# Last rank product moved ahead of its neighbours, 34 expert pairs in pass 1, and additions of eight tiles inside pass 2

## Chip, core and metric

One core of one Trainium2 chip runs the whole kernel. The metric is device time in microseconds (us) from launch to end, the median of several runs. All times inside the kernel are those of one profiled execution, counted from its first instruction.

## What is computed

Two transformer blocks on 2 x 1024 tokens of width 128. The first is attention with 16 heads and normalised queries and keys, beside a gated network whose operands are quantised to FP4 blocks. The second is linear attention with 4 heads, beside a mixture of experts. The change lies in the second:

```python
xn = _layernorm(x)
x = x + _L1_attn_ref(xn, ...) + _L1_ffn_ref(xn, ...)

# _L1_ffn_ref, T = 2048 tokens, 160 experts, 8 of them per token
probs = sigmoid(x @ router_w.T + expert_bias)
top_w, top_idx = top_k(probs, 8)
top_w = top_w / (sum(top_w) + 1e-9) * 2.5
combine = zeros((T, 160)).at[arange(T)[:, None], top_idx].set(top_w)
h1 = silu(einsum('th,eih->eti', x, w_gate))
routed = einsum('eti,ehi->th', h1 * combine.T[:, :, None], w_down)
shared = silu(x @ w_gate_shared.T) @ w_down_shared.T
```

## The kernel before

The 2048 tokens are 16 tiles of 128. The mixture is computed in two ways at once. The last five tiles (11 to 15) go the dense way: each of 160 experts, taken as 80 pairs, is applied to all their tokens, and the product is weighted by the token's combine weight, zero for most. The first eleven (`NS = 11`) go the sparse way: each token's row is scattered to a slot of its expert, blocks of four slot tiles (42 blocks, `NBT`) are computed, and the results are gathered back and added with their weights.

The dense way is cut in two passes. A pair has two chunks (`DC = 2`) of 384 and 256 tokens, and a chunk takes a product `gate` (L1904), ScalarE's SiLU (L790), VectorE's multiplication `weigh` (L1334) and a product `down` (L1911). `NP1` pairs are done in pass 1 (chunks 0 to `G1`), then comes the sparse stage, then pass 2 (chunks `G1` to `G2`). With 30 pairs in pass 1, pass 2 has 100 chunks. In pass 1 the weights of all pairs are transposed too (`weights_T`, L1831, 34 of 40 groups, spread evenly by `weights_at`, L303), and VectorE evaluates the slot table and weights.

**Before pass 1** the router runs, with the order of every engine written out by hand:

- TensorE: `route(r)` (L1710, L1711) makes the logits of two tiles. `rank(r)` (L1727) makes the ranks of the chosen tokens of tile pair r in bank 7: a first product (L1735), then 2r products of the earlier tiles (L1737), then three of its own (L1739 to L1741), and behind them two products (L1743) that add the pair to the total in bank 6. `last_rank` (L1745) completes that total with tile 10. `x_T(g)` (L1692, L1700) makes eight transposes. `k_T`, `q_T`, `v_tiles`, `exp_T`, `context`, `mix_w`, `shared_gate` and `attn_shared` belong to the attention and the shared expert; `combine_T(i)` transposes the dense tiles' combine weights.
- ScalarE: `probabilities(r)` (L683) is the sigmoid of `route(r)`. `ranks(r)` (L703) copies ranks from the banks; `ranks(5)` copies `less` too, the counts per expert. `exp_k(b)` (L729) is the exponential of the keys, `v1`, `q1`, `exp_T` are evictions (L581).
- VectorE: `choose_slots(r)` takes the top eight of a pair of tiles, six times. Then come `k_max(0)` (L1236), `first_slots` (L1247, waits for `less`), `rows(0)` (row numbers of tiles 0 to 3), `k_max(1)`, and `choose(0..2)` (combine weights of the dense tiles), and after the context `rows(1)` (tiles 4 to 10).
- GpSimd: 88 scatters of 128 rows each (L546), tile by tile and in order, those of tiles 0 to 3 after `rows(0)`, the rest after `rows(1)`.

SyncE issues the other transfers in one queue: weights (L399), combine weights of each pair (L404), and, once all scatters have landed, at iteration `G1 - 11`, the first four input loads (L408), each of a block. TensorE's first transposes of inputs (L1943) stand at chunk `G1 - 4`.

**After the sparse stage** GpSimd waits for the last stores of outputs and issues 88 gathers (L572), eight per tile, into six buffers (`YSLOTS`). VectorE adds them in `add_routed(t, k0)` (L1435), two rows per call, four calls per tile. Tiles 0 to 5 are added inside pass 2, from chunk 17 on, one tile in ten chunks: four chunks with a call each and six without. When pass 2 is over, the dense result is transposed and added (L1454), and then tiles 6 to 10 are added. For tile 10 each call waits for its own two gathers. SyncE stores the tiles as they are done.

Of the kernel before, what the change touches and what calls it, by code (L numbers as in the profile page):

```python
# [13 lines left out]
P = 128  # L14


def two_block_layer_kernel(
# [11 lines left out]
    NC = T // CH  # L29
# [19 lines left out]
    NE, INTER, _ = e_gate.shape  # L49
# [4 lines left out]
    TOPK = 8  # L54
    NS = 11
    ND = NT - NS
    NR = -(-NS // 2)
# [3 lines left out]
    DC = len(DTILES)  # L61
# [4 lines left out]
    NBT = NTL // QB  # L66
    BIG = 32768.0
    ROUND = 1.5 * 2.0 ** 23
    NP1 = 30
    G1, G2 = DC * NP1, DC * NP  # L70
    NGRP = NP // 2
    AHEAD = 4
    YSLOTS = 6
    FIRST = 4
    WK1 = 46
    EARLY = 6
    EPS = 1e-5
    assert D == P and T % CH == 0 and P < NE <= 2 * P and 2 * INTER == P and HD1 * H1 == P
# [2 lines left out]
    with es:  # L81
# [276 lines left out]
        def _(sp):  # L358
# [105 lines left out]
                sp.wait_ge(S["fo_dve"], c + 1)  # L464
                sp.dma_start(out_t[:, t:t + DTILES[c], :], X[:, t:t + DTILES[c], :]).then_inc(S["stored"], 16)

            for t in range(0, 6, 2):
                store_sparse(t, 2)
            for c in range(DC):
                store_dense(c)  # L470
            for t in range(6, NS):
                store_sparse(t, 1)
            sp.wait_ge(S["stored"], 16 * (3 + DC + NS - 6))


        @block.gpsimd
# [102 lines left out]
        def _(act):  # L579
# [93 lines left out]
            def x_T(g):  # L673
                act.wait_ge(S["xT_pe"], g + 1)
                copy(XT[:, CH * g:CH * g + CH], bank(2)).then_inc(S["xT_act"], 1)
                act.wait_ge(S["h1_pe"], g + 1)
                nc.scalar.activation(HT[:, CH * g:CH * g + CH], bank(3), ACT.Identity,
                                     bias=cols[:, 3:4], scale=cols[:, 2:3]).then_inc(S["h1_act"], 1)

            def probabilities(r):  # L680
                act.wait_ge(S["rt_pe"], r + 1)
                dst = PRS[:, 2 * r:2 * r + 2, :] if r < NR else prd[:, 2 * (r - NR):2 * (r - NR) + 2, :]
                nc.scalar.activation(dst, logits(r), ACT.Sigmoid).then_inc(S["pr_act"], 1)  # L683
# [17 lines left out]
            roots(B + NG, range(NT - GT, NT))  # L701

            def ranks(r):  # L703
                act.wait_ge(S["rank_pe"], r + 1)
                o = bank(6 if r == NR - 1 else 7)
                if r == NR - 1:
                    copy(less[:, :], o[:, NE:2 * NE]).then_inc(S["less_act"], 1)
                n = len(pair(r))
                copy(KEY[:, 2 * r:2 * r + n, :], o[:, 0:n * NE].rearrange("p (t e) -> p t e", t=n))\
                    .then_inc(S["z_act"], 1)  # L710
# [8 lines left out]
            def q1(c, k):  # L719
                act.wait_ge(S["q_pe"], c + 1)  # L720
                copy(Q1[:, CH * c:CH * c + CH], bank(k)).then_inc(S["q_act"], 1)

            def v1(g):
                act.wait_ge(S["v_pe"], g + 1)
                copy(V1[:, GT * g:GT * g + GT, :], bank(6).rearrange("p (t n) -> p t n", t=GT)).then_inc(S["v_act"], 1)
# [30 lines left out]
            ranks(2)  # L756
            probabilities(5)
            ranks(3)
            ranks(4)
            ranks(5)  # L760
            x_T(NG - 1)
            v1(0)
            probabilities(6)
            probabilities(7)
            exp_k(0)
            v1(1)
            q1(2, 2)
            q1(3, 3)
            v1(2)
            exp_T(0, 0)  # L770
            exp_T(1, 1)
# [62 lines left out]
        def _(dve):  # L834
# [366 lines left out]
            def choose(i):  # L1201
                n = len(DENSE[i])
                t0 = DENSE[i][0]
                prs = PRS[:, t0:t0 + n, :] if t0 < 2 * NR else prd[:, t0 - 2 * NR:t0 - 2 * NR + n, :]
                w = cw[:, t0 - NS:t0 - NS + n, :]
                dve.wait_ge(S["pr_act"], t0 // 2 + 1)
                top_sets(prs, top, n)
                nc.vector.reduce_sum(tsum[:, 0:n], top[:, 0:n, :], AX.X)
                dve.drain()
                TT(w, prs, rest[:, 0:n, :], ALU.subtract)  # L1210
                nc.vector.tensor_scalar_add(tsum[:, 0:n], tsum[:, 0:n], 1e-9)
                dve.drain()
                nc.vector.reciprocal(tsum[:, 0:n], tsum[:, 0:n])
                dve.drain()
                for t in range(n):
                    last = TS(w[:, t, :], w[:, t, :], tsum[:, t:t + 1], ROUTED_SCALE, ALU.mult, ALU.mult)
                last.then_inc(S["cp_dve"], 1)
# [16 lines left out]
            def k_max(b):  # L1234
                dve.wait_ge(S["k_pe"], CB * (b + 1))
                nc.vector.tensor_reduce(kmax[:, b:b + 1], PS[:, 2 * b:2 * b + CB, :], AX.XY, ALU.max, negate=True)\  # L1236
                    .then_inc(S["km_dve"], 1)
# [59 lines left out]
            norms(range(NT - GT, NT))  # L1297
            for r in range(NR):
                choose_slots(r)
            k_max(0)  # L1300
            first_slots()
            rows(0)
            k_max(1)
            choose(0)
            choose(1)
            choose(2)
            dve.wait_ge(S["ek_act"], B)
            nc.vector.reciprocal(krec[:, :], ksum[:, :])
# [117 lines left out]
            def add_routed(t, k0):  # L1426
                s = t % YSLOTS
                if t == NS - 1:
                    dve.wait_ge(S[f"yl{k0 // 2}"], 32)
                elif k0 == 0:  # L1430
                    dve.wait_ge(S[f"yg{s}"], 16 * TOPK * (t // YSLOTS + 1))
                for k in range(k0, k0 + 2):
                    dve.drain()
                    xs = X[:, t, :]
                    last = STT(xs, YG[s][:, k, :], wk[:, t, k:k + 1], xs, ALU.mult, ALU.add)  # L1435
                if k0 == TOPK - 2:
                    last.then_inc(S["add_dve"], 1)
# [3 lines left out]
            for g in range(G1, G2):  # L1441
                if g + AHEAD - 1 < G2:
                    weigh(g + AHEAD - 1)
                t, k = (g - G1 - 17) // 10, (g - G1 - 17) % 10
                if g >= G1 + 17 and t < 6 and k < TOPK // 2:
                    add_routed(t, 2 * k)
            dve.wait_ge(S["d_pe"], G2)
            nc.vector.tensor_copy(MT[:, DW:DCW], bank(1)[:, 0:DCW - DW]).then_inc(S["mt_dve"], 1)
            for c in range(DC):
# [2 lines left out]
                dve.wait_ge(S["fo_pe"], c + 1)  # L1452
                xs = X[:, t:t + n, :]
                TT(xs, xs, bank(4 + c)[:, 0:P * n].rearrange("p (t n) -> p t n", t=n), ALU.add).then_inc(S["fo_dve"], 1)  # L1454
            for t in range(6, NS):
                for k in range(TOPK // 2):
                    add_routed(t, 2 * k)

# [2 lines left out]
        def _(pe):  # L1461
# [241 lines left out]
            def route(r):  # L1703
                pe.wait_ge(S["xT_act"], r // 2 + 1)
                if r >= 2:
                    pe.wait_ge(S["pr_act"], r - 1)
                for t in range(2):
                    tt = 2 * r + t
                    o = bank(4 + r % 2)[:, NE * t:NE * t + NE]
                    MM(o, XT[:, P * tt:P * tt + P], rT[:, :], start=True, stop=False)  # L1710
                    last = MM(o, ident[:, :], ebias[:, :], start=False, stop=True)  # L1711
                last.then_inc(S["rt_pe"], 1)
# [9 lines left out]
            def rank_region(r):  # L1722
                return bank(6 if r == NR - 1 else 7)[:, 0:2 * NE].rearrange("p (t e) -> p t e", t=2)
# [2 lines left out]

            def rank(r):  # L1727
                both = rank_region(r)
                total = rank_region(NR - 1)
                if r == 0:  # L1730
                    pe.wait_ge(S["rank_pool"], 1)
                    MM(bank(6)[:, 0:2 * NE], rank_all[:, :], rank_none[:, :], start=True, stop=True, skip_group_check=True)
                else:
                    pe.wait_ge(S["z_act"], r)
                MM(bank(7)[:, 0:2 * NE], rank_all[:, :], rank_none[:, :], start=True, stop=True, skip_group_check=True)  # L1735
                for t in range(2 * r):
                    MM(both, rank_all[:, :], chosen[:, t:t + 1, :].broadcast_to([P, 2, NE]), **add)  # L1737
                pe.wait_ge(S["pick_dve"], r + 1)
                MM(both[:, 0, :], rank_own[:, :], chosen[:, 2 * r, :], **add)  # L1739
                MM(both[:, 1, :], rank_all[:, :], chosen[:, 2 * r, :], **add)  # L1740
                MM(both[:, 1, :], rank_own[:, :], chosen[:, 2 * r + 1, :], **add).then_inc(S["rank_pe"], 1)  # L1741
                for t in range(2 * r, 2 * r + 2):
                    MM(total, rank_all[:, :], chosen[:, t:t + 1, :].broadcast_to([P, 2, NE]), **add)  # L1743

            def last_rank():  # L1745
                total = rank_region(NR - 1)
# [94 lines left out]
            q_T(0, 2)  # L1841
            route(2)
            rank(0)
            pe.wait_ge(S["h1_act"], NG - 1)
            q_T(1, 3)
            route(3)
            rank(1)
            route(4)
            rank(2)
            route(5)  # L1850
            rank(3)
            rank(4)
            x_T(NG - 1)
            last_rank()
            route(6)
            v_tiles(0)
            route(7)
            pe.wait_ge(S["xT_act"], NG)
            q_T(2, 2)
            pe.wait_ge(S["h1_act"], NG)  # L1860
            v_tiles(1)
            q_T(3, 3)
            v_tiles(2)
            pe.wait_ge(S["ek_act"], 1)
            exp_T(0, 0)
            exp_T(1, 1)
            v_tiles(3)
            pe.wait_ge(S["q_act"], NC)
            k_T(1)
            pe.wait_ge(S["pr_act"], NT // 2)  # L1870
            shared_gate(0)
            combine_T(0)
# [173 lines left out]
```

## Time and profile before

| | us |
|---|---|
| median of 3 runs | 707.78 (704.22 to 708.56) |
| the profiled execution | 707.92 |
| its span, first to last instruction | 706.2 |
| TensorE busy | 628.7 (89%) |
| ScalarE busy | 462.5 (65%) |
| VectorE busy | 458.9 (65%) |
| GpSimd busy | 246.1 (35%) |

The span is what the trace shows; the rest of the execution's time lies around it. The busy shares are sums over stages that have different limits. A matrix product in fp32 is counted as two instructions. GpSimd's issue of an indirect transfer counts as busy time; the transfer itself is not in it. The mean granted clock of TensorE was 0.967 of full speed.

### The profile page before, as it was taken

The page shows a single profiled execution, that of the slowest core. Times are in us where ns is not written, and L with a number is a line of the kernel's source. Part 1 is how long each engine was busy: PE and PEld are TensorE (multiplying, and loading weights), DVE is VectorE, ACT ScalarE, POOL GpSimd, SP SyncE. Part 2 cuts the span into 40 slices and gives each one's busy share as a digit, 9 for nine tenths or more (in the row PEclk, how much of TensorE's full clock was granted, in tenths as well). Part 3 has the DMA queues.
Part 4 walks back from the last instruction along what each step waited for, and adds up shares of the span by engine and source line. Part 5 has one row for each costly group of instructions (what it writes and reads, how often), then busy time and mean ns, then how long its engine had stood idle before and what let it go on. Part 6 is the DMA issues. An engine that isn't in the chain of part 4 may idle for free.

```text
span 706.2 us, 12948 instructions
## 1 busy us (share of the span) xinstructions
PE 628.7 (89%) x4134; PEld 381.1 (54%) x4134; DVE 458.9 (65%) x1368; ACT 462.5 (65%) x671; POOL 246.1 (35%) x399
## 2 busy tenths in 40 slices
PE   5858899999999999899988999949999999999980
PEld 3522222222222222388767777639999987777750
DVE  7787966653764768656755787625566564766557
ACT  4859989899999999757463344416777763344430
POOL 1750000000000000000077777754343427777773
PEclk9969999999999999999999999979999999999995
DMA  8999940000000000001016999937777737878751
GB/s 240 381 309 281 334 157 1 1 1 1 1 1 1 1 1 1 1 1 61 1 61 209 295 287 295 268 121 213 222 223 226 222 149 213 201 200 208 206 155 55
DMA packets 83337, 102.51 MB, mean 145 GB/s; under 512 B 29318, under 2 KB 45990, under 8 KB 83270
## 3 DMA queue, kind: packets, MB, share of 16 engines
q1 hardware_dynamic: 77638, 90.14, 43.0%
q0 software_dynamic: 5632, 11.55, 6.4%
q8 instruction: 34, 0.56, 0.3%
q14 instruction: 33, 0.27, 0.1%
HBM read 66.64 MB, written 45.50 MB: 159 GB/s over the span
## 4 chain that ended last, share of the span: by engine, by line
PE 51%; DVE 15%; POOL 12%; issue 10%; ACT 9%; DVEq 2%; DMA 1%; POOLq 0%; ACTq 0%
POOL expert_inputs L546 12%; ACT E L634 8%; PE PS L1911 8%; PE PS L1904 8%; PE PS L1535 6%; PE PS L1962 6%; PE PS L1952 5%; PE PS L1943 3%; PE PS L1521 3%; DVE X L1435 2%; PE PS L1681 2%; PE PS L1584 2%; PE PS L1487 2%; PE PS L1609 1%; DVE qy L900 1%
## 5 line engine op out<-in xcount | busy, mean ns | idle before, releaser
L634 ACT ACTIVATE E<-PS 128x1536 f32<-128x1536 f32 x171 | 233.8, 1522 | 14.9 <-PE PS L1521 14.4
L1535 PE MATMUL PS<-E,VS 128*32 128x512 f32 x1024 | 137.1, 616 | 1.2 <-DVE OS L975 1.2
L790 ACT ACTIVATE SI<-PS 128x384 f32<-128x384 f32 (+1 forms) x160 | 69.7, 436 | 97.7 <-PE PS L1904 93.0
L1334 DVE TENSOR_TENSOR HM<-SI,CWB 128x384 f32<-128x384 f32 (+1 forms) x160 | 77.8, 491 | 58.6 <-ACT SI L790 55.5
L1911 PE MATMUL PS<-HM,W 128*128 128x384 f32 (+1 forms) x320 | 113.0, 437 | 1.3 <-DVE HM L1334 1.3
L1904 PE MATMUL PS<-XT,W 128*128 128x384 f32 (+1 forms) x320 | 111.6, 433 | 0.0
L546 POOL DMA_INDIRECT expert_inputs<-XN,rows_i x88 | 88.6, 1006 | 51.0 <-issue 26.5
L1399 DVE SCALAR_TENSOR_TENSOR hTb<-at_slot,even_to,PS 128x128 f32<-128x128 f32 x168 | 47.1, 343 | 52.5 <-ACT PS L809 52.5
L1521 PEld LDWEIGHTS PS<-QT,KT 32*128 32x128 f16 x512 | 16.5, 91 | 114.2 <-ACT E L634 96.0
L1521 PE MATMUL PS<-QT,KT 32*128 32x512 f16 x512 | 67.2, 390 | 12.0 <-ACT E L634 10.5
L491 POOL COPY VS<-V 128x256 f32<-128x256 f32 x8 | 4.3, 544 | 207.0 <-PE PS L1535 188.8
L1911 PEld LDWEIGHTS PS<-HM,W 128*128 128x128 f32 x320 | 61.0, 192 | 26.3 <-issue 1.6
L1904 PEld LDWEIGHTS PS<-XT,W 128*128 128x128 f32 x320 | 57.8, 190 | 19.3
L561 POOL COPY XT<-W 128x128 f32 x168 | 42.0, 293 | 60.8 <-PE PS L1952 60.8
L1962 PE MATMUL PS<-W,hTb 128*128 x336 | 46.1, 280 | 0.5 <-DVE hTb L1399 0.5
L1952 PE MATMUL PS<-HT,XT 128*128 128x128 f32 x336 | 44.8, 277 | 0.0
L1952 PEld LDWEIGHTS PS<-HT,XT 128*128 128x128 f32 x336 | 41.5, 194 | 0.6 <-issue 0.6
L1962 PEld LDWEIGHTS PS<-W,hTb 128*128 128x128 f32 x336 | 40.8, 191 | 1.4 <-issue 1.4
L1535 PEld LDWEIGHTS PS<-E,VS 128*32 128x32 f32 x1024 | 21.6, 109 | 35.6 <-issue 35.5
L572 POOL DMA_INDIRECT XN<-expert_outputs,rows_i x32 | 32.1, 1005 | 19.3 <-DMA expert_outputs<-w_raw 9.8
L1943 PE MATMUL PS<-ident,Hn 128*128 128x128 f32 x168 | 26.6, 282 | 12.1 <-DMA Hn<-expert_inputs 10.2
L581 ACT ACTIVATE W<-PS 128x512 f32<-128x512 f32 (+4 forms) x41 | 21.7, 556 | 22.5 <-PE PS L1831 17.8
(307 smaller groups left out, 981.8 us busy)
## 6 DMA issues: line engine op xcount, KB each, us to landing
CWB<-combine_weights SPq DMA_DIRECT2D x160, 160.0 KB
expert_inputs<-zeros SPq DMA_DIRECT2D x6, 1792.0 KB, 16.8
Hn<-expert_inputs SPq DMA_DIRECT2D x42, 256.0 KB, 3.5
expert_outputs<-w_raw SPq DMA_DIRECT2D x42, 256.0 KB, 3.7
w_raw<-expert_weights SPq DMA_DIRECT2D x40, 256.0 KB, 6.3
expert_outputs<-zeros SPq DMA_DIRECT2D x1, 5632.0 KB, 19.2
expert_weights<-in_L_ffn_w_gate_dram SPq DMA_DIRECT2D x4, 1280.0 KB, 9.0
expert_weights<-in_L_ffn_w_down_dram SPq DMA_DIRECT2D x8, 640.0 KB, 8.5
```

What stands on the lines that cost most here:

```text
L546: pool.indirect_dma_start(out=xs_dram, out_offset=bass.IndirectOffsetOnAxis(ap=rows_i[:, t, k:k + 1], axis=0), in_=XN[:, t, :], in_offset= ...
L634: nc.scalar.activation(E[:, g % RING, 0:w, :], PS[:, 3 * (g % 2):3 * (g % 2) + w, :], ACT.Exp, scale=SCALE0).then_inc(S["exp_act"], 1)
L790: nc.scalar.activation(SI[:, g % 2, 0:n], gate_bank(g)[:, 0:n], ACT.Silu).then_inc(S["s_act"], 1)
L1334: TT(HM[:, g % 4, 0:n], SI[:, g % 2, 0:n], CWB[:, w % 4, at:at + n], ALU.mult)\
L1399: last = STT(hTb[:, b % 2, P * j:P * j + P], at_slot[:, :], even_to[:, n:n + 1], bank(2 + b % 2)[:, P * j:P * j + P], ALU.is_lt, ALU.mult)
L1521: last = MM(bank(3 * (g % 2) + u % 3), KT[r, n, P * k:P * k + P], QT[r, n, CH * c:CH * c + CH], start=True, stop=True)
L1535: last = MM(PS[32 * c:32 * c + 32, 6, :], VS[:, s, k, c, :], E[:, u // 3 % RING, u % 3, :], start=(k == 0), stop=(k == NB - 1), skip_group ...
L1904: MM(gate_bank(g)[:, 0:n], W[:, w, 0, :], XT[:, NS * P + at:NS * P + at + n], start=True, stop=True)\
L1911: MM(bank(c)[:, 0:n], W[:, w, 1, :], HM[:, g % 4, 0:n], start=(w == 0), stop=(w == NP - 1), skip_group_check=True).then_inc(S["d_pe"], 1)
L1943: last = TR(bank(6 + b % 2)[:, P * j:P * j + P], XSB[:, b % 4, j, :], ident[:, :])
L1952: last = MM(bank(2 + b % 2)[:, P * j:P * j + P], WGb[:, b % 2, P * j:P * j + P], xsT[:, b % 2, P * j:P * j + P], start=True, stop=True)
L1962: last = MM(bank(4 + b % 2)[:, P * j:P * j + P], hTb[:, b % 2, P * j:P * j + P], Wd[:, bass.ds(at[j], P)], start=True, stop=True)
```

## The change

Four things are changed together.

1. TensorE's order: the two additions to the total leave `rank(r)` and become `sums(r)`. `sums(2)` goes ahead of route(5) and rank(2), and `last_rank` ahead of `rank(4)` and `x_T(3)`. ScalarE's `ranks(5)` goes ahead of `ranks(4)`, with the counts of the semaphore exchanged. VectorE does `k_max(0)` after `rows(0)` and `k_max(1)` after `choose(1)`.
2. TensorE does `q_T(3, 3)` and `k_T(1)` before `v_tiles(1)` and `v_tiles(2)`; ScalarE's `probabilities(6)` and `v1(1)` move to match.
3. `NP1` is 34 instead of 30: eight more chunks in pass 1, eight fewer in pass 2. Everything counted from `G1` moves along.
4. `IN_PASS = 8`: tiles 0 to 7, not 0 to 5, are added inside pass 2, tile t from chunk 17 + floor(47t/5) on. Three tiles are left behind it.

```diff
-    NP1 = 30
+    NP1 = 34
+    IN_PASS = 8
...
-                act.wait_ge(S["rank_pe"], r + 1)
+                act.wait_ge(S["rank_pe"], r + 1 if r < NR - 2 else 2 * NR - 2 - r)
...
             ranks(3)
+            ranks(5)
             ranks(4)
-            ranks(5)
             x_T(NG - 1)
+            probabilities(6)
             v1(0)
-            probabilities(6)
             probabilities(7)
             exp_k(0)
-            v1(1)
             q1(2, 2)
             q1(3, 3)
+            v1(1)
...
-            k_max(0)
             first_slots()
             rows(0)
-            k_max(1)
+            k_max(0)
             choose(0)
             choose(1)
+            k_max(1)
             choose(2)
...
-                t, k = (g - G1 - 17) // 10, (g - G1 - 17) % 10
-                if g >= G1 + 17 and t < 6 and k < TOPK // 2:
-                    add_routed(t, 2 * k)
+                for t in range(IN_PASS):
+                    k = g - G1 - 17 - 47 * t // 5
+                    if 0 <= k < TOPK // 2:
+                        add_routed(t, 2 * k)
...
-            for t in range(6, NS):
+            for t in range(IN_PASS, NS):
...
+
+            def sums(r):
+                pe.wait_ge(S["pick_dve"], r + 1)
                 for t in range(2 * r, 2 * r + 2):
-                    MM(total, rank_all[:, :], chosen[:, t:t + 1, :].broadcast_to([P, 2, NE]), **add)
+                    MM(rank_region(NR - 1), rank_all[:, :], chosen[:, t:t + 1, :].broadcast_to([P, 2, NE]), **add)
...
             rank(0)
+            sums(0)
...
             rank(1)
+            sums(1)
             route(4)
+            sums(2)
+            route(5)
             rank(2)
-            route(5)
+            sums(3)
             rank(3)
+            sums(4)
+            last_rank()
             rank(4)
             x_T(NG - 1)
-            last_rank()
             route(6)
...
             q_T(2, 2)
             pe.wait_ge(S["h1_act"], NG)
+            q_T(3, 3)
             v_tiles(1)
-            q_T(3, 3)
+            pe.wait_ge(S["q_act"], NC)
+            k_T(1)
             v_tiles(2)
...
             v_tiles(3)
-            pe.wait_ge(S["q_act"], NC)
-            k_T(1)
```

SyncE's stores follow the same count: tiles 0 to 7 two at a time, then the dense tiles, then 8, 9 and 10.

## Rows read from the trace of the kernel before

**Rows 1.** Busy time by stretch: PE, PEld, DVE, ACT, POOL, then PEclk, DMA share, GB/s

```profile
385.00:463.20 78.20, 77.67 (x370) 56.16 (x369) 58.03 (x186) 34.20 (x75) 60.19 (x60) 1.00 0.95 273
463.20:473.30 10.10, 0.00 (x0) 0.00 (x0) 1.75 (x11) 0.00 (x0) 6.83 (x13) 0.73 0.28 89
473.30:478.90 5.60, 5.55 (x22) 4.64 (x23) 0.00 (x0) 1.38 (x3) 0.05 (x1) 0.57 1.02 285
```

**Rows 2.** The chain that ended last, around the scatters: start us, us, what

```profile
354.23 1.22 POOL expert_inputs L546
...
468.35 2.23 DMA expert_inputs<-XN,rows_i
470.59 2.62 DMA Hn<-expert_inputs
473.35 1.09 PE PS L1943 x4
```

**Rows 3.** The same chain through the router's ranks, 339.95 to 347.14 us

```profile
339.95 0.14 PE PS L1735
...
342.20 0.14 PE PS L1735
...
343.39 0.45 ACT KEY L581
...
343.88 0.31 PE PS L1735
...
346.63 0.07 PE PS L1748
...
347.14 0.32 DVE tl L1250
```

**Rows 4.** Timeline of ScalarE and VectorE there: start, us, instruction, [idle before <-releaser]

```profile
342.23 0.44 ACT L683 ACTIVATE PRS<-PS 128x320 f32<-128x320 f32 x1 [0.92 <-PE PS L1711]
...
343.81 1.22 DVE L1236 TENSOR_REDUCE kmax<-PS 128x1 f32<-128x1024 f32 x1
```

**Rows 5.** Timeline between the router and pass 1, VectorE, ScalarE and TensorE

```profile
359.48 1.23 DVE L1236 TENSOR_REDUCE kmax<-PS 128x1 f32<-128x1024 f32 x1 [6.14 <-PE PS L1766]
...
360.74 1.11 ACT L729 ACTIVATE W<-PS,kmax 128x1024 f32<-128x1024 f32 x1 [2.38 <-DVE kmax L1236]
...
362.69 0.30 PE L1759 MATMUL PS<-ident,W 128*128 128x128 f32 x1 [2.24 <-DVE W L1216]
...
384.04 0.89 DVE L1334 TENSOR_TENSOR HM<-SI,CWB 128x384 f32<-128x384 f32 x2 [2.43 <-DMA CWB<-combine_weights]
```

**Rows 6.** Gathers: first, 81st and last of 88; landing of all; landing of the last eight

```profile
582.01 1.26 POOL L572 DMA_INDIRECT XN<-expert_outputs,rows_i  x1 [9.84 <-DMA expert_outputs<-w_raw]
...
686.31 0.94 POOL L572 DMA_INDIRECT HT<-expert_outputs,rows_i  x1 [0.30 <-issue]
...
695.08 0.99 POOL L572 DMA_INDIRECT HT<-expert_outputs,rows_i  x1 [0.30 <-issue]
...
DMA to landing us min/median/max: 2.4/3.7/4.6
...
HT<-expert_outputs,rows_i POOLq DMA_INDIRECT x8, 2.6
```

**Rows 7.** VectorE's additions: tiles 0 and 5 begin, then all after pass 2

```profile
599.71 0.78 DVE L1435 SCALAR_TENSOR_TENSOR X<-XN,wk,X 128x128 f32<-128x128 f32 x2
...
653.54 0.80 DVE L1435 SCALAR_TENSOR_TENSOR X<-HT,wk,X 128x128 f32<-128x128 f32 x2
...
687.21 6.75 DVE L1435 SCALAR_TENSOR_TENSOR X<-XN,wk,X 128x128 f32<-128x128 f32 x16
...
700.89 3.33 DVE L1435 SCALAR_TENSOR_TENSOR X<-HT,wk,X 128x128 f32<-128x128 f32 x8
```

**Rows 8.** SyncE's queue: input loads from the fifth on; landing of all input loads

```profile
477.36 7.53 SPq L408 DMA_DIRECT2D Hn<-expert_inputs  x5
...
DMA to landing us min/median/max: 2.6/3.5/5.7
```

More of the change, by code:

```diff
@@ L465, in store_dense @@
                 sp.dma_start(out_t[:, t:t + DTILES[c], :], X[:, t:t + DTILES[c], :]).then_inc(S["stored"], 16)
-            for t in range(0, 6, 2):
+            for t in range(0, IN_PASS, 2):
                 store_sparse(t, 2)
@@ L470, in _ @@
                 store_dense(c)
-            for t in range(6, NS):
+            for t in range(IN_PASS, NS):
                 store_sparse(t, 1)
-            sp.wait_ge(S["stored"], 16 * (3 + DC + NS - 6))
+            sp.wait_ge(S["stored"], 16 * (IN_PASS // 2 + DC + NS - IN_PASS))
         @block.gpsimd
@@ L1454, in _ @@
                 TT(xs, xs, bank(4 + c)[:, 0:P * n].rearrange("p (t n) -> p t n", t=n), ALU.add).then_inc(S["fo_dve"], 1)
-            for t in range(6, NS):
+            for t in range(IN_PASS, NS):
                 for k in range(TOPK // 2):
@@ L1728, in rank @@
                 both = rank_region(r)
-                total = rank_region(NR - 1)
                 if r == 0:
```

## The prediction

> **What bounds the kernel now.** I read the windows view first. Pass 1, to 463.2 us, keeps TensorE busy for 77.67 of 78.20 us; then it does nothing for 10.1 us, and the 5.6 us after that run at a mean granted clock of 0.57, which is almost wholly the lower of its two levels, 1.2 GHz and not 2.4 [rows 1]. That is the hole to look at. The chain of waits says who owns it: GpSimd issues 88 scatters of the routed rows from 354.23 on, the last at 468.35; they have landed at 470.59, the first load of expert inputs takes 2.62 us more, and the first transposes start at 473.35 [rows 2]. So before the sparse stage two chains race: the router's selection plus 88 scatters, and pass 1. The first loses by 10 us. Its start is in the chain from 339.95 to 347.14 [rows 3], with the queues around it in the timelines [rows 4]. Third, the tail. The gathers are issued by GpSimd from 582.01 to 695.08 without ever waiting for a free buffer [rows 6]; the dense work of pass 2 is over when VectorE begins to add five remaining tiles at 687.21, and it adds until 704.2 [rows 7]. At the end VectorE binds, with the gathers close behind.
>
> **The selection.** rank(4) started at 343.88 and last_rank's product at 346.63; between them lay rank(4) with its sums and the eight transposes of x_T(3). ScalarE then copied `less`, and first_slots began at 347.14, 0.51 after the product [rows 3]. Now the order is route(4), sums(2), route(5), rank(2), sums(3), rank(3), sums(4), last_rank, rank(4). From 339.95 to 342.20 TensorE did rank(2), its sums and route(5), without a pause [rows 3]; in the order sums, route, rank they end at 342.20 again, only rank(2) is now the last and not the first of them. Here the edit costs something: ScalarE's probabilities(5) stands behind ranks(2) in its queue, and that now waits for rank(2). It went out at 342.23 and ended at 342.67 [rows 4]; now ranks(2) goes out there, and probabilities(5) some 0.35 later (an estimate, a little under the 0.44 of such an operation). VectorE's last selection ran from there to 343.81, 1.1 us; it ends near 344.2. TensorE meanwhile waits for ranks(2) (342.7) and does rank(3), which took 1.19 (342.20 to 343.39) and now begins with the 0.31 of a first product after a wait [rows 3] in place of 0.14, 1.35 in all, and sums(4), two products of 0.14: 344.3. From last_rank's product to first_slots 0.51 as before: first_slots starts at 344.85 instead of 347.14, **2.3 us earlier**. k_max(0) no longer stands before it (it filled time in which VectorE waited anyway). So rows(0) ends, the scatters start and, with 88 of them at their present pitch of (468.35 - 354.23) / 87 = 1.31 us, the first inputs land 2.3 us earlier: 473.2 - 2.3 = 470.9. Bounds: 0 (probabilities(5) late by more than I think, or TensorE's modelled ends too early) and 2.8 (347.14 less the last selection's end of 344.2).
>
> **What is late next.** k_max(0), 1.22 us [rows 4], follows rows(0), whose result lets the scatters start: it ends near 352.5, and exp_k(0) hardly moves, because its queue holds x_T, v1(0) and two probabilities before it. k_max(1) started at 359.48 after VectorE had waited 6.14 us for k_T(1), and choose(0) behind it held combine_T(0) on TensorE for 2.24 us, to 362.69 [rows 5]. Now choose(0) and choose(1) fill that wait, and k_T(1) goes out before v_tiles(2). What remains on this path is ScalarE: exp_k(1), which went out at 360.74 after a wait of 2.38 for the maximum [rows 5], now follows the eviction of v1(3), which k_T(1) pushes back, near 361.1 by my count. exp_T(2,0) waits for it instead of standing behind combine_T(0): a gain of 0 to 1, I take **0.5 us**. SyncE's loads of the combine weights hang on the same stretch (weights_T(3)), so the first multiplication of pass 1, which waited for them until 384.04 [rows 5], comes at 383.5. rows(1) keeps its place behind mixed(1), before pass 1; the scatters need it only for the 33rd, near 354.2 - 2.3 + 32 x 1.31 = 393.8.
>
> **Four more pairs in pass 1.** A chunk takes, by 50 iterations between 599.71 and 653.54 [rows 7], 1.077 us. Eight chunks are 8.6 us. The 34 groups of weight transposes stay the same number, spread over 62 iterations and not 54. So pass 1 runs out at 463.2 - 0.5 + 8.6 = 471.3, within half a microsecond of the inputs' 470.9. SyncE waits for the scatters 11 iterations before the end, as before, with all combine weights of pass 1 loaded. Behind that wait stand four input loads, then the combine weights of four pairs, before the fifth input load, at 477.36 [rows 8]; shifted by 2.3 it goes out at 475.1 and, with a median landing of 3.5 [rows 8], is there at 478.6. TensorE wants it near 479.4 (two blocks after the third transposes, near 474.7; 42 blocks lie in the 103 us from 478.9 to the first gather, so one is at most 2.45). If late, it costs 1 to 2 us once.
>
> With no rest the clock is not lost: the 5.55 us of work at 0.57 are 3.2 at full clock, a gain of **2.35 us** (nothing, if a rest remains and the clock falls again). So the sparse stage, from its third input transposes on, comes earlier by (473.35 - 471.3) + 2.35 = **4.4 us**. Its 42 blocks are untouched, so the first gather goes out at 577.6.
>
> **Pass 2 and the tail.** Pass 2 loses 8.6 us. Each tile of additions is 3.4 us (two in 6.75 and a small gap, eight additions in 3.33) [rows 7], and two more tiles go into VectorE's idle time in pass 2. VectorE would be free for tile 8 at 687.2 - 4.4 - 8.6 = 674.2, and three tiles need 10.2 us. But the gathers move by 4.4 only. In the old times, the last went out at 695.08 and landed 2.6 later, 697.7 [rows 6]; then the last pair of additions, 2 x 0.42 = 0.83, and the 2.0 that passed from the last addition (704.2) to the end of the span (706.2): 700.5. Less 4.4: a span of **696.1**. That is 10.1 us off 706.2. The profiled execution took 707.92 against its span of 706.2, 1.7 more, so **697.8 us**; the median of the three runs shown, 707.78, is the same within 0.2.
>
> Does any tile in pass 2 come before its rows? In old times, tile t starts at 599.71 + 1.077 x floor(47t/5); tile 7 at 669.7. Its last gather, the 64th, went out near 582.01 + 63 x 1.30 = 663.9 and landed by 667.6 at the median landing of 3.7, 668.5 at the longest, 4.6 [rows 6]. So it is tight but met, and a miss holds VectorE, and TensorE behind it, for a microsecond in a pass with 9 to spare.
>
> What speaks against more additions beside gathers? The last eight gathers (686.31 to 695.08) went out while VectorE added back to back from 687.21; their pitch was 1.25 us, where the mean of all 88 is 1.30 [rows 6, 7]. By these rows the pitch doesn't move. The Trainium skill ("SBUF — State Buffer", SBUF: two separate sides) says of indirect transfers that VectorE in a two-port mode locks GpSimd out of writing descriptors, for the whole instruction. By that rule the additions newly laid beside gathers would each stop one; by the rows the price is nothing.
>
> **Rivals.**
> 1. *The hole is only partly closed.* The scatters don't start earlier (the probabilities are late), or one of the two arrivals slips by some microseconds, so that a rest and the low clock return. Then the sparse stage gains 0 to 2.3: span 698.2 to 700.5, 699.9 to 702.2 us. For it: the new order puts ScalarE's copy before the last probabilities. Against: the steps add to 2.3.
> 2. *VectorE locks the gathers out.* The 16 additions of two tiles, 0.4 us each, delay as many gathers: 6.4 us, so 704.2 us. Against: the last eight gathers' rows. By the rule named above this is how it would go.
> 3. *The gathers don't bind.* If they ran ahead, the end would be 674.2 + 10.2 + 2.0 = 686.4, 688.1 us: all of 4.4, of 8.6 and of two tiles' 6.8 counted. Against: 88 issues at 1.30 us are 114 us, which nothing in the change shortens.
> 4. *Slower: the scatters stretch.* The DMA engines' share was 0.95 in pass 1 [rows 1]; now the combine weights of four more pairs are loaded beside the scatters. If the pitch went from 1.31 to 1.48, the inputs would land 15 us later and the kernel would take 702.2 + 12.7 = 715, slower; below 1.48 it isn't. Against: the same weight traffic is spread over more time, and the gathers, in a later and less loaded stretch, keep nearly the same pitch, 1.30.
>
> **How the numbers follow.** My forecast 0.70; rival 1 0.16; rival 2 0.06; rival 3 0.04; rival 4 0.04. A hundredth (7.1 us, about what a measurement can tell from no change) puts the limits at 700.7 and 714.9. Rival 1 lies on both sides of the first; rival 2 and the milder half of rival 4 are within it. Faster 0.84, same 0.13, slower 0.03. The range: below, 2.8 for the selection, 1 for the stretch after and a shorter landing give 695.5; above, rival 1's 702.2 with a little for a late input load, 703.
>
> **What would show it.** first_slots at 344.8 and the first scatter near 352; pass 1's last product and the first input transposes both near 471, at a granted clock of 1.0; first gather near 577.6; an idle VectorE before tiles 9 and 10, each wait ended by a gather; the last gather near 690.7. It is wrong if TensorE still waits for microseconds near 471, if the gathers' pitch rises above 1.3, or if VectorE adds without rest to the end.

## The result, and the profile after

The changed kernel is faster, by less than half of what was forecast.

| | before | after |
|---|---|---|
| median of 6 runs, us | 706.13 (704.22 to 708.56) | 701.97 (700.94 to 704.55) |
| ratio, 95% interval | | 0.9940 (0.9912 to 0.9968) |
| profiled execution, us | 707.92 | 701.30 |
| its span, us | 706.2 | 699.6 |

The medians differ by 4.2 us; 10.1 was forecast. The two profiled spans differ by 6.6, but 3.6 of that arose before anything that was changed: route(3) began at 336.73 in one and at 333.11 in the other. Such a difference comes with the execution: over the profiled runs below, first_slots of the new order begins anywhere from 341.2 to 344.9. So I compare stretches of a trace, or times of before less 3.6; a time of after plus 3.6 I call one in old times.

The timeline of VectorE, ScalarE and TensorE after, in the router and up to pass 1 (start, us, instruction, [idle before <-releaser]), against [rows 3 to 5]:

```profile
338.61 0.44 ACT L582 ACTIVATE KEY<-PS 128x320 f32<-128x320 f32 x1 [1.81 <-PE PS L1742]
338.95 0.43 ACT L684 ACTIVATE PRS<-PS 128x320 f32<-128x320 f32 x1
...
340.27 0.33 DVE L1200 TENSOR_TENSOR W<-PRS,W 128x160 bf16<-128x160 f32 x1
341.34 0.32 DVE L1251 TENSOR_REDUCE tl<-less 128x80 f32<-128x160 f32 x1 [0.74 <-ACT less L582]
...
356.30 1.11 ACT L730 ACTIVATE W<-PS,kmax 128x1024 f32<-128x1024 f32 x1
...
379.19 0.88 PE L1920 MATMUL PS<-HM,W 128*128 128x384 f32 x2 [1.05 <-DVE HM L1335]
```

The last step of the selection ends at 340.6 (340.27 + 0.33), and first_slots stands at 341.34 instead of 347.14 - 3.6 = 343.5: 2.2 us earlier. The same holds in every execution: from the start of route(3) to first_slots it is 10.4 us in all four with the old order and 8.2 in all eight with the new one. The last probabilities (338.95) do go out 0.34 behind the copy of the ranks, the cost foreseen. The last row is pass 1's first product down. Before it was at 384.74, 37.6 behind first_slots; now it is 37.8 behind. Pass 1 came 1.9 us forward, not 0.5.

Then the stretch before the sparse stage, in the windows view (PE, PEld, DVE, ACT, POOL, PEclk, DMA share, GB/s), against [rows 1]:

```profile
379.20:465.20 86.00, 85.80 (x402) 62.90 (x402) 61.76 (x193) 37.99 (x83) 66.44 (x67) 1.00 0.93 269
465.20:469.30 4.10, 0.18 (x1) 0.00 (x0) 2.19 (x13) 0.00 (x0) 2.33 (x7) 1.00 0.45 135
469.30:474.30 5.00, 4.97 (x23) 4.19 (x24) 0.00 (x0) 1.54 (x3) 0.21 (x1) 0.66 0.96 263
```

and in the chain that ended last (start us, us, what), against [rows 2]:

```profile
463.53 2.99 DMA expert_inputs<-XN,rows_i
466.54 2.65 DMA Hn<-expert_inputs
469.33 0.63 PE PS L1952 x4
```

The rest is not gone: 10 us have become 4, and the clock still falls. The first transposes (0.63) run at 2.4 GHz; from 470.6 on, 1.3 us after the rest, the granted clock is 1.2 GHz. The scatters ran from 348.44 and had landed at 466.54, 118.1 us; before it was 470.59 - 354.23 = 116.4.

The tail, as the timelines of VectorE and GpSimd show it, against [rows 6, 7]:

```profile
578.30 1.26 POOL L573 DMA_INDIRECT XN<-expert_outputs,rows_i  x1 [9.74 <-DMA expert_outputs<-w_raw]
...
674.88 3.33 DVE L1436 SCALAR_TENSOR_TENSOR X<-Hn,wk,X 128x128 f32<-128x128 f32 x8
683.73 3.33 DVE L1436 SCALAR_TENSOR_TENSOR X<-Hn,wk,X 128x128 f32<-128x128 f32 x8 [5.52 <-DMA Hn<-expert_outputs,rows_i]
...
691.12 0.94 POOL L573 DMA_INDIRECT HT<-expert_outputs,rows_i  x1 [0.30 <-issue]
...
693.80 0.78 DVE L1436 SCALAR_TENSOR_TENSOR X<-HT,wk,X 128x128 f32<-128x128 f32 x2 [1.84 <-DMA HT<-expert_outputs,rows_i]
```

The first gather is at 578.30, and before at 582.01 - 3.6 = 578.4: the sparse stage ends no earlier at all. VectorE now waits for tiles 9 and 10, as forecast, and has added all at 694.6. But the span ends at 699.6, 5.0 later and not 2.0. The instructions of the program's closing line say why (first of after, then of before; an instruction's durations are in ns, "to" gives its start):

```profile
L82 POOLq EVENT_SEMAPHORE  x2: 17/17/17, 699.4 to 699.5; - x2
...
L82 POOLq DRAIN  x1: 22222/22222/22222, 677.1 to 677.1; - x1
...
L82 SPq DRAIN  x1: 7/7/7, 696.3 to 696.3; - x1
```

```profile
L81 POOLq EVENT_SEMAPHORE  x2: 17/17/17, 706.0 to 706.1; - x2
L81 POOLq DRAIN  x1: 22517/22517/22517, 680.8 to 680.8; - x1
...
L81 SPq DRAIN  x1: 7/7/7, 706.0 to 706.0; - x1
```

At the end every engine drains and they meet. After, SyncE is there at 696.3, with the last store landed. GpSimd's drain lasts from 677.1 for 22.2 us, to 699.3, which is 8.2 us behind the issue of its last gather at 691.12. Before, it ended at 703.3, also 8.2 to 8.3 us behind the last issue (695.08), and it cost nothing: SyncE came at 706.0. The view of waits puts SyncE's last wait down to TensorE's queue, which had long been done:

```profile
SPq L82 <- PEq L82: 3.2, 1, 3.2
```

From here my theory, A: the kernel's end is GpSimd's. It is the time at which the sparse stage is over, plus 88 gathers, plus 8.2 us. Everything else in the change moves only what ends before that. The rival, B, is the forecast: the last addition and its store end the kernel, and the parts gain what they take away.

### The profile page after: what moved, and what is told of

The parts are those of the page before. It is cut to its first block, busy times and chain, and to the rows that moved or that the text cites. A ratio compares the mean times of both kernels' runs of the same rounds, so it can differ in the third digit from the quotient of the medians.

```text
span 699.6 us, 12946 instructions
## 1 busy us (share of the span) xinstructions
PE 626.2 (90%) x4134; PEld 380.7 (54%) x4134; DVE 458.8 (66%) x1368; ACT 462.9 (66%) x671; POOL 248.0 (35%) x399
## 4 chain that ended last, share of the span: by engine, by line
PE 61%; DVE 12%; ACT 10%; issue 7%; POOL 4%; DMA 3%; DVEq 2%; SPq 0%; POOLq 0%; ACTq 0%
PE PS L1913 10%; PE PS L1920 10%; ACT E L635 8%; PE PS L1537 6%; PE PS L1971 6%; PE PS L1961 5%; PE PS L1952 3%; PE PS L1523 3%; PE PS L1683 2%; PE PS L1835 2%; POOL Hn L573 2%; PE PS L1586 2%; PE PS L1489 2%; POOL XN L573 1%; PE PS L1611 1%
## 5 line engine op out<-in xcount | busy, mean ns | idle before, releaser
L635 ACT ACTIVATE E<-PS 128x1536 f32<-128x1536 f32 x171 | 233.8, 1518 | 13.1 <-PE PS L1523 12.5
L1537 PE MATMUL PS<-E,VS 128*32 128x512 f32 x1024 | 135.2, 608 | 1.2 <-DVE OS L976 1.2
L582 ACT ACTIVATE w_raw<-PS 128x512 f32<-128x512 f32 x42 | 25.1, 598 | 15.9 <-PE PS L1971 15.3
```

The lines of the kernel that those rows point to most:

```text
L635: nc.scalar.activation(E[:, g % RING, 0:w, :], PS[:, 3 * (g % 2):3 * (g % 2) + w, :], ACT.Exp, scale=SCALE0).then_inc(S["exp_act"], 1)
L1537: last = MM(PS[32 * c:32 * c + 32, 6, :], VS[:, s, k, c, :], E[:, u // 3 % RING, u % 3, :], start=(k == 0), stop=(k == NB - 1), skip_group ...
```

## The experiments

Stretches of all profiled executions, in us. "Down" is pass 1's first product down. "Scatters" runs from the first scatter's issue to the first input load's, which waits for all to land. "Sparse" runs from the first input transposes to the first gather. "Drain" is the end of GpSimd's drain less the issue of the last gather, "SyncE" the end of the span less SyncE's own drain. Each row is one execution; the ratio beside it comes from all runs of the kernel.

| kernel | first_slots to down | scatters | rest | clock falls | sparse | first_slots to first gather | drain | SyncE | ratio |
|---|---|---|---|---|---|---|---|---|---|
| before | 37.6 | 116.4 | 10.2 | yes | 108.7 | 234.9 | 8.3 | 0.2 | |
| order alone | 37.5 | 116.9 | 8.3 | yes | 108.1 | 234.9 | 8.3 | 0.2 | 0.9978 |
| pairs alone | 37.3 | 117.7 | 4.5 | yes | 109.3 | 236.8 | 8.2 | 3.3 | 0.9960 |
| additions alone | 37.8 | 115.2 | 8.4 | yes | 108.6 | 233.8 | 8.2 | 3.4 | 0.9963 |
| pairs and additions | 36.9 | 117.3 | 4.5 | yes | 109.2 | 236.4 | 8.2 | 3.3 | 0.9960 |
| after | 37.8 | 118.1 | 4.0 | yes | 109.0 | 237.0 | 8.2 | 3.3 | 0.9940 |
| after, six tiles in pass 2 | 37.4 | 118.0 | 4.6 | yes | 107.8 | 235.7 | 8.2 | 3.4 | 0.9927 |
| 35 pairs | 38.2 | 116.8 | 0.5 | no | 106.7 | 233.3 | 8.2 | 3.4 | 0.9928 |
| 36 pairs | 37.8 | 116.1 | none | no | 106.2 | 234.0 | 8.2 | 3.4 | 0.9914 |
| 36 pairs, six tiles in pass 2 | 37.6 | 117.5 | none | no | 105.8 | 233.5 | 8.2 | 3.4 | 0.9934 |
| two additions fewer | 37.6 | 118.0 | 4.5 | yes | 110.0 | 237.8 | 8.2 | 5.4 | 0.9956 |
| two gathers fewer | 39.1 | 117.0 | 2.0 | no | 106.3 | 233.2 | 8.1 | 3.1 | 0.9896 |

### The order alone

The changed kernel with `NP1 = 30` and the additions as before, their place in the loop included.

```diff
-    NP1 = 34
+    NP1 = 30
...
-    IN_PASS = 8
+    IN_PASS = 6
```

Expected: 

> Only the new order of the router and of what follows it; 30 pairs in pass 1 and six tiles in pass 2 as before. Theory A (the order moves both chains before the sparse stage alike): from first_slots to the first product down of pass 1 it stays 37.7 us (37.6 before, 37.9 after), the rest of TensorE before the sparse stage stays near 10 us, and the kernel gains what first_slots gains, 2.2 us: ratio 0.997. Theory B (my prediction's sizes: only 0.5 of it reaches pass 1): 39.4 us between the two, a rest of 8.4 us, the same 2.2 us of gain at the end. The rest tells them apart, not the time.

Measured: 704.91 us, 0.9978 (0.9956 to 1.0000). The time is less by 1.6 us and its interval just touches no change, so the gain of 2.2 is shown by the traces (8.2 against 10.4 us from route(3) to first_slots) and not by the time alone. 37.5 us lie between first_slots and the first product down, so the order moves pass 1 as much as the scatters, as A says. The rest was 8.3 us:

```profile
468.75 1.09 PE L1951 MATMUL PS<-ident,Hn 128*128 128x128 f32 x4 [8.27 <-DMA Hn<-expert_inputs]
```

That was B's number, so the rest did not tell them apart as I had said. It is shorter for another reason: in pass 1 TensorE waited 2.5 us for loads of weights in this execution, and 0.4 in that of before. The rest was as short (8.4) with the additions alone, in the old order. So it differs by 2 us between kernels with the same 30 pairs, whatever their order.

### The pairs alone

```diff
-    NP1 = 30
+    NP1 = 34
```

Expected: 

> Only NP1 = 34, old order, six tiles in pass 2. Theory A (the end of the kernel is set by GpSimd: its closing drain ends 8.3 us after its last gather was issued, and the gathers move with the sparse stage alone): a rest of about 4 us before the sparse stage, the clock still lost, the gathers hardly earlier; VectorE has added all by about 699 against the gathers' 698, so the end is the drain's, 703.5, and the gain 2.5 us, ratio 0.996. Theory B (my prediction: full use of the hole and a free end): clock kept, gathers 2.4 us earlier or more, gain 5 to 8 us.

Measured: 703.87 us, 0.9960 (0.9939 to 0.9981): 2.8 us, A's 2.5 and not B's 5 to 8. Half the rest is filled, and the first gather comes no earlier but later: from first_slots it is 236.8 us, where before it was 234.9. The whole gain is at the end. VectorE's last additions wait for gathers, as its timeline shows:

```profile
693.57 0.94 POOL L572 DMA_INDIRECT HT<-expert_outputs,rows_i  x1 [0.30 <-issue]
...
696.19 0.78 DVE L1435 SCALAR_TENSOR_TENSOR X<-HT,wk,X 128x128 f32<-128x128 f32 x2 [1.82 <-DMA HT<-expert_outputs,rows_i]
```

The span ends 3.3 us after SyncE is done, with GpSimd's drain, by the instructions of the closing line:

```profile
L81 POOLq DRAIN  x1: 22563/22563/22563, 679.2 to 679.2; - x1
...
L81 SPq DRAIN  x1: 7/7/7, 698.7 to 698.7; - x1
```

### The additions alone

The loop behind pass 2 and SyncE's stores follow `IN_PASS`, here and wherever it changes.

```diff
+    IN_PASS = 8
...
-                t, k = (g - G1 - 17) // 10, (g - G1 - 17) % 10
-                if g >= G1 + 17 and t < 6 and k < TOPK // 2:
-                    add_routed(t, 2 * k)
+                for t in range(IN_PASS):
+                    k = g - G1 - 17 - 47 * t // 5
+                    if 0 <= k < TOPK // 2:
+                        add_routed(t, 2 * k)
```

Expected: 

> Only the additions of tiles 6 and 7 moved into pass 2; 30 pairs, old order. VectorE is done with tile 10 some 6.8 us earlier than before, or when the last gather is there. Theory A (GpSimd's drain ends the kernel, 8.3 us after its last gather was issued): VectorE's last addition near 698.5, the end 3.4 us and more behind the last store's issue, gain 2.5 us. Theory B (the last store ends the kernel, 2.0 us after the last addition): gain 5.5 us.

Measured: 703.71 us, 0.9963 (0.9940 to 0.9986): 2.6 us by the ratio, A's 2.5. Taking 6.8 us of work off VectorE's end is worth 2.6, because before, GpSimd's drain ended 2.8 us ahead of the end, and 0.2 of that comes behind any drain.

### Pairs and additions together

The kernel before with `NP1 = 34` and the edit of the additions just shown.

Expected: 

> 34 pairs and eight tiles in pass 2, with the old order of the router. Theory A (each of the two only brings VectorE's end under that of GpSimd's drain, so together they bring no more than either, 0.9960 and 0.9963 alone): 0.996, and VectorE waits for the gathers of tile 9 and of tile 10. Theory B (their gains add): 0.992.

Measured: 703.99 us, 0.9960 (0.9938 to 0.9981). That is the ratio of either alone, and B's 0.992 is outside the interval. Their gains do not add.

### The changed kernel with the additions where they were

```diff
-    IN_PASS = 8
+    IN_PASS = 6
...
-                for t in range(IN_PASS):
-                    k = g - G1 - 17 - 47 * t // 5
-                    if 0 <= k < TOPK // 2:
-                        add_routed(t, 2 * k)
+                t, k = (g - G1 - 17) // 10, (g - G1 - 17) % 10
+                if g >= G1 + 17 and t < 6 and k < TOPK // 2:
+                    add_routed(t, 2 * k)
```

Expected: 

> The changed kernel with tiles 0 to 5 added in pass 2, one in ten chunks, as before; tiles 6 to 10 behind it. Theory A (gathers bind): VectorE is free 13 us earlier than before, adds 6, 7 and 8 without a pause and still waits for the gathers of tile 9 or 10; the time is that of the changed kernel within 0.1%. Theory B (VectorE binds the end): 6.8 us slower, ratio to the kernel before 1.003.

Measured: 701.74 us, 0.9927 (0.9900 to 0.9954), beside 701.97 of the changed kernel; the ratios overlap, and the miss of my 0.1% is within their intervals. VectorE's five tiles, 17 us of additions after pass 2, fit in front of the last gathers:

```profile
677.05 6.75 DVE L1436 SCALAR_TENSOR_TENSOR X<-XN,wk,X 128x128 f32<-128x128 f32 x16
683.89 6.75 DVE L1436 SCALAR_TENSOR_TENSOR X<-Hn,wk,X 128x128 f32<-128x128 f32 x16
...
695.55 0.78 DVE L1436 SCALAR_TENSOR_TENSOR X<-HT,wk,X 128x128 f32<-128x128 f32 x2 [1.65 <-DMA HT<-expert_outputs,rows_i]
```

With 34 pairs in pass 1, the fourth part of the change does nothing that can be measured.

### The end: two additions fewer, two gathers fewer

The first kernel leaves out the last two additions of tile 10, the second their gathers too. Neither computes tile 10 fully. In the first, SyncE waits at its end for the two gathers that no addition waits for any more, so that they have landed.

```diff
             def add_routed(t, k0):
                 s = t % YSLOTS
+                if t == NS - 1 and k0 == TOPK - 2:
+                    return
...
-                if k0 == TOPK - 2:
+                if k0 == (TOPK - 4 if t == NS - 1 else TOPK - 2):
                     last.then_inc(S["add_dve"], 1)
```

In the first kernel alone, SyncE:

```diff
                 store_sparse(t, 1)
+            sp.wait_ge(S["yl3"], 32)
```

Without the gathers too:

```diff
-                for k in range(TOPK):
+                for k in range(TOPK - 2 if t == NS - 1 else TOPK):
                     pool.indirect_dma_start(
                         out=YG[t % YSLOTS][:, k, :], out_offset=None, in_=y_dram,
```

Expected, additions left out: 

> The changed kernel without the last two additions of tile 10 (left out, with the wait for their gathers; SyncE waits for these instead, so that they have landed). All 88 gathers are issued. Theory A (GpSimd's drain ends the kernel): the last store goes out 2.5 us earlier and the end stays where it was, 8.3 to 8.5 us behind the issue of the last gather. Theory B (the last store ends it): 2.5 us earlier.

Expected, gathers left out too: 

> The changed kernel without the last two gathers of tile 10 and their two additions. Theory A: last gather 2.5 us earlier and the end with it, 8.3 to 8.5 us behind it. Theory B: 2.5 us earlier too. Only beside the kernel that leaves out the additions alone does it tell: A wants a difference of 2.5 us between the two, B none.

Measured: 703.16 us, 0.9956 (0.9930 to 0.9982), without the additions: no gain over the changed kernel. Without the gathers: 697.94 us, 0.9896 (0.9853 to 0.9938). The first one's trace is the plainest:

```profile
L82 POOLq EVENT_SEMAPHORE  x2: 17/17/17, 701.5 to 701.5; - x2
...
L82 POOLq DRAIN  x1: 22260/22260/22260, 679.1 to 679.1; - x1
...
L82 SPq DRAIN  x1: 7/7/7, 696.2 to 696.2; - x1
```

```profile
693.19 0.94 POOL L574 DMA_INDIRECT HT<-expert_outputs,rows_i  x1 [0.30 <-issue]
```

SyncE is done at 696.2, every store and gather has landed, and the kernel ends at 701.6, because GpSimd's drain ends at 701.4, 8.2 us after its last gather's issue. That settles A against B. What in the drain takes this time stays open: its whole length, 22.1 to 22.6 us, is as constant in the twelve executions as the 8.1 to 8.3 us behind the last issue, and when the gathers move, both move with them.

The difference between the two kernels, 0.6% or 4 us, is more than A's 2.5, which the two intervals still allow; B's zero is just outside of what they allow. In the profiled execution of the second the rest was shorter and the clock did not fall:

```profile
468.09 0.63 PE L1954 MATMUL PS<-ident,Hn 128*128 128x128 f32 x4 [1.96 <-DMA Hn<-expert_inputs]
```

Its sparse stretch was 106.3 us, where the executions in which the clock fell have 107.8 to 110.0. Both kernels have the same code before the tail, so the length of the rest, and with it the clock, can differ with the same code. How often it does is not known from one profiled execution of each.

### 35 and 36 pairs

```diff
-    NP1 = 34
+    NP1 = 36
```

The kernel with 35 pairs has 35 here; the third has 36 and the additions of six tiles where they were.

Expected, 36: 

> The changed kernel with 36 pairs in pass 1: 4.3 us more work in the rest of 4.1 us before the sparse stage. Theory A: no rest and no fall of the clock, so the 5.0 us at 0.66 become 3.3 and the gathers and the end come 1.7 us earlier than in the changed kernel, less some tenths if the scatters are slowed again by a longer pass 1 (they lost 1.7 us by it so far). Theory B (any work added to pass 1 stretches the scatters in proportion, 1.7 us for four pairs): the inputs land 0.9 us later and a rest of some tenths stays; gain over the changed kernel 0.8 or nothing.

Expected, 35: 

> The changed kernel with 35 pairs in pass 1, 2.15 us more work in the rest of about 4 us. Theory A (the scatters' landing sets the start of the sparse stage, and what can still be won there is only the clock, which a rest of 2 us does not cost, as one run with a rest of 1.96 us shows): a rest near 2 us, no fall of the granted clock before 480, the time from the first input transposes to the first gather near 106.3 us as in the kernel with 36 pairs (109.0 in the changed kernel), and its time, ratio 0.9915. Theory B (the work taken out of the rest is what gains): half way between 34 and 36 pairs, and the clock falls.

Expected, 36 with the additions where they were: 

> 36 pairs, the new order, and tiles 0 to 5 in pass 2 at the old places. Theory A: VectorE, free near 667, adds 6, 7 and 8 without a pause by 678 and waits for the rest; the time is that of 36 pairs with eight tiles in pass 2 within 0.1%, 0.9914: the third part of the change is idle. Theory B: the additions outside pass 2 cost what they last, up to 6.8 us.

Measured: 700.31 us, 0.9914 (0.9880 to 0.9948), with 36; 700.42 us, 0.9928 (0.9895 to 0.9960), with 35; 701.44 us, 0.9934 (0.9912 to 0.9957), with 36 and six tiles in pass 2. The windows view with 36 pairs, up to the third input transposes and beyond:

```profile
382.60:472.50 89.90, 89.90 (x418) 66.18 (x419) 63.41 (x197) 39.71 (x87) 65.52 (x68) 1.00 0.98 276
472.50:478.00 5.50, 5.23 (x39) 4.55 (x38) 3.76 (x20) 2.96 (x5) 3.34 (x13) 1.00 1.02 271
478.00:573.00 95.00, 92.66 (x801) 90.74 (x800) 57.33 (x242) 67.38 (x119) 38.62 (x154) 1.00 0.75 215
```

TensorE does not rest and its granted clock stays at 1.00. With 35 pairs it rests for 0.5 us, not the 2 expected, and the clock holds too:

```profile
469.60 0.63 PE L1952 MATMUL PS<-ident,Hn 128*128 128x128 f32 x4 [0.51 <-DMA Hn<-expert_inputs]
```

The sparse stretch is 106.7 us with 35 pairs, 106.2 and 105.8 with 36, against 109.0 of the changed kernel; the 106.3 expected by A holds. From first_slots to the end it is 354.1, 354.7 and 354.7 us, and 356.7 to 359.1 in the five executions with 34 pairs and a fallen clock. But that is mostly the way back to where 30 pairs had been: there the first gather is 233.8 to 234.9 us behind first_slots, with 34 pairs and a fallen clock 235.7 to 237.8, with the clock kept 233.2 to 234.0. With 30 pairs and eight tiles in pass 2 the old order also had 354.9 us to the end, in one execution.

In time, the three kernels lie 0.1 to 0.3% under the changed one, and all intervals overlap: they are faster than the kernel before; that they are faster than the changed kernel is suggested by the traces and not shown by the times. The kernel with six tiles missed the 0.1% that I had given it (0.9934 against 0.9914), within the intervals. B's time for 35 pairs, half way between 34 and 36, cannot be told from A's; its fall of the clock did not come. The best median of the kernels that compute everything is that of 36 pairs.

## Why the prediction was right or wrong

The direction was right and the time lay in the range. The size was wrong: 10.1 us forecast, 4.2 measured. That the time lay in the range is in part luck: the range, 695.5 to 703, was laid from 707.78 as the time before, and with three more runs that is 706.13. As a change it was 4.8 to 12.3 us, and 4.2 is outside.

In the profiled executions the gain is 3.0 us (6.6 - 3.6), 7.1 less than forecast, and two steps account for it. The last gather was to go out at 690.7 in old times and went out at 694.7: 4.0 us, from the hole that was to close and the clock that was to hold. And the span ended 8.4 us behind that issue where the prediction had 5.4: 3.0 us, from GpSimd's drain.

**The selection**: right. 2.3 us forecast, 2.2 measured, with probabilities(5) late by 0.34 where 0.35 was taken.

**What is late next**: failed in its size. "I take 0.5 us", and it was 1.9. The wait was the one foreseen: TensorE's exp_T(2,0) waits for the exponential exp_k(1), and that stands behind the eviction of v1(3).

```profile
355.81 0.60 ACT L582 ACTIVATE W<-PS 128x512 f32<-128x512 f32 x1 [0.27 <-PE PS L1783]
...
357.55 1.09 PE L1790 MATMUL PS<-ident,W 128*128 128x128 f32 x8 [0.41 <-ACT W L730]
```

But exp_k(1) went out at 356.30, which is 359.9 in old times, and not near 361.1: my count put v1(3) 1.2 us too late, and exp_T(2,0) comes 1.8 earlier than before. No run has the first part of the change without the second, so which of them moved pass 1 is not separated. The runs without the new order and those with it have the same 36.9 to 38.2 us from first_slots to pass 1 (39.1 in the one with two gathers fewer). So the order moves both runners of the race, and the hole stays open by what I had let the scatters gain on pass 1.

**Four more pairs**: the chunks were sized right, but pass 1 as a whole took 7.75 us more (first to last product down, 78.4 and 86.2) and not 8.6. Waits for weight loads, 0.4 before and 0.2 after, are a small part of these 0.85; the rest of it is not traced. And the inputs landed 1.7 us later against the first scatter. With 1.4 too little taken for the order, these sum to 1.4 + 0.85 + 1.7 = 3.95 us, less the 0.3 by which TensorE would have come late: 3.65 of the 4.0 us of rest that were measured. So what happened at the hole is rival 1, which had 0.16, in its second form: TensorE came 2.3 us sooner than forecast and the inputs 2.0 later. Its price, 699.9 to 702.2 us, was also worked out with 2.0 behind the last addition, so that 701.97 lies in it confirms no more than the range does.

**The clock**: the 2.35 us failed with the rest. Where the rest was 2.0, 0.5 or none, the clock held, and the sparse stretch was 105.8 to 106.7 us against 107.8 to 110.0, some 2.5 us on the mean: the term itself was sized right.

**The sparse stage earlier by 4.4**: 0.1 measured in the profiled execution. The order gave 2.2, and 2.1 were lost again: the first gather is 237.0 us behind first_slots, before 234.9, of which 1.7 lie in the scatters. In five executions with 34 pairs and a fallen clock it is 235.7 to 237.8. So filling half of the hole did not bring the gathers forward, it came with later ones.

**Pass 2 and the tail**: VectorE behaves as forecast, with its waits of 5.5 us at tile 9 and up to 1.8 at tile 10. The step that failed here is "the 2.0 that passed from the last addition to the end of the span". That was the distance in a kernel where GpSimd's drain was over by then. After, it is 5.0. GpSimd's drain was in no row that I had drawn on; with its 8.2 us the forecast would have been 690.7 + 8.2 + 0.2 = 699.1 in place of 696.1, by my own time for the last gather.

**More additions beside gathers**: the pitch of the gathers is (691.12 - 578.30) / 87 = 1.30 us as before, with two more tiles added among them: the rows were right. Of its 87 distances, the 46 in which an addition ran are 1.29 us on the mean and the 41 others 1.31, so rival 2 did not happen. The Trainium skill ("SBUF — State Buffer", SBUF: two separate sides) gives the lock to VectorE instructions in a two-port mode, and to those with two SBUF inputs against a GpSimd operation that reads SBUF. The additions have two inputs in SBUF; these gathers show no stop by them. Whether they are in a two-port mode, the traces do not say.

**Rivals 3 and 4**: gathers that do not bind, and a slower kernel by stretched scatters, did not happen. The stretch itself exists: six executions with 34 pairs have 117.0 to 118.1 us of scatters, three with 30 have 115.2 to 116.9. With 35 and 36 pairs it is 116.1 to 117.5, so it does not grow with the pairs, and its cause stays open.

So the gain is: 2.2 us from the order, and 2.6 from VectorE's end drawn in under GpSimd's, for which either the four pairs or the two tiles would have been enough. The sum, 4.8, is within the interval of the measured 4.2 (2.3 to 6.2 us). In the profiled execution 2.1 of it were lost again before the first gather, which with 0.3 for slightly closer gathers makes its 3.0. Whether the four pairs cause that loss or it differs between executions by itself, one execution of each kernel does not settle; the runs' times show no loss for the pairs alone (2.8 us gained).

## What to carry to other kernels

Before pricing a shorter tail, look at what each engine does in the closing line of the program, not only at the chain of busy work: an engine that has issued its last transfer may still be draining, and the next gain ends there. When two chains race to one point, ask of a reordering which of them it moves; if both, the hole between them stays. A rest that is only halved can keep most of its price, as the clock falls all the same (1.7 us here by the 5.0 us at 0.66, 2.4 before by the 5.6 at 0.57): fill it until the clock holds, or leave it.

## What had not been expected of the hardware

- GpSimd's closing drain ends 8.1 to 8.3 us after the issue of its last indirect transfer in all twelve profiled executions, though that transfer lands after 2.4 to 2.7 us; with all data landed, the program still waited 5.4 us for it.
- After a rest of 4.0 to 4.6 us TensorE's granted clock still began at its upper level in two executions (transposes of 0.63 and not 1.09 us) and fell under load 1.3 and 0.7 us later, so a full-speed first instruction does not mean that the rest was free.
- The same code ahead of the change differs by up to 4.6 us between executions (route(3) begins from 333.0 to 337.6), with or without a fall of the clock near 300 us; single spans would have shown the change half again as large as it is.
